# Reordering the start, the setup copies and the filler matmuls in the first stretch of a fused attention and expert kernel

**Profiler page.** The page is one execution under the profiler, slowest core; times in us unless marked ns, Lnnn a source line. Parts: engine busy times, 40 slices in busy tenths (PEclk is TensorE's granted clock), DMA queues, the critical chain, the costliest instruction groups (busy, mean ns, idle before and its releaser), DMA issues.

```text
span 644.7 us, 10312 instructions
## 1 busy us (share of the span) xinstructions
PE 602.9 (94%) x3253; PEld 433.8 (67%) x3253; DVE 438.5 (68%) x1286; ACT 268.2 (42%) x653; POOL 295.6 (46%) x576
## 2 busy tenths in 40 slices
PE   5988889899999999799999998799999998999998
PEld 2555536586789745587779764588679874676886
DVE  5878579667387679866287759866558746654463
ACT  2425065466333046466333136456434214574020
POOL 1718168864241348864232148874323047762000
PEclk9999998899999999999999999979999998999999
DMA  8910000000000000000000000000000000000000
GB/s 292 384 56 3 17 4 2 0 2 1 2 0 2 17 18 4 1 2 1 2 1 2 18 16 1 2 2 1 2 0 2 2 17 0 2 0 2 1 1 17
DMA packets 8729, 14.41 MB, mean 22 GB/s; under 512 B 908, under 2 KB 7372, under 8 KB 8420
## 3 DMA queue, kind: packets, MB, share of 16 engines
q1 hardware_dynamic: 8676, 13.76, 6.1%
HBM read 12.70 MB, written 1.05 MB: 21 GB/s over the span
## 4 chain that ended last, share of the span: by engine, by line
PE 68%; DVE 18%; POOL 5%; issue 5%; ACT 3%; DMA 1%; DVEq 0%; POOLq 0%; SPq 0%; ACTq 0%
PE bank L596 15%; PE bank L494 11%; PE ob L468 7%; PE bank L554 6%; PE bank L573 4%; PE tb L457 4%; PE bank L540 3%; DVE tt L937 3%; DVE ssq L1006 2%; PE bank L618 2%; PE bank L569 2%; PE bank L565 2%; DVE lr L928 2%; PE zb L449 2%; DVE m L1003 2%
## 5 line engine op out<-in xcount | busy, mean ns | idle before, releaser
L772 POOL TENSOR_SCALAR tt<-tt,gmn 128x256 f32<-128x256 f32 x128 | 81.6, 649 | 50.1 <-DVE gmn L937 49.5
L540 PE MATMUL bank<-wqkv_sb,hT 128*128 128x512 f32 x192 | 93.8, 625 | 0.8 <-ACT v_sb L680 0.8
L704 ACT ACTIVATE prob<-bank,sneg,rms 128x128 f32<-128x128 f32 (+1 forms) x128 | 64.0, 508 | 68.6 <-DVE sneg L1035 68.3
L494 PE MATMUL bank<-m,wgu_sb 128*128 128x128 f32 (+1 forms) x480 | 86.6, 330 | 0.7 <-DVE early L1082 0.6
L815 POOL TENSOR_TENSOR m<-early,rope_s 128x256 f32<-128x256 f32 x80 | 72.0, 923 | 29.5 <-ACT early L685 29.3
L831 POOL TENSOR_SCALAR prob<-prob,srcp 128x128 f32<-128x128 f32 (+1 forms) x128 | 54.2, 441 | 55.4 <-DVE srcp L1106 55.3
L494 PEld LDWEIGHTS bank<-m,wgu_sb 128*128 128x128 f32 x480 | 71.2, 191 | 8.6 <-DVE early L1082 2.0
L468 PEld LDWEIGHTS ob<-feat,gpT 128*128 128x128 f32 x512 | 63.7, 195 | 0.9 <-issue 0.5
L928 DVE SCALAR_TENSOR_TENSOR lr<-zs 128x512 f32<-128x512 f32 x64 | 49.8, 780 | 21.0 <-ACT zs L663 19.2
L468 PE MATMUL ob<-feat,gpT 128*128 128x33 f32 x512 | 63.6, 269 | 0.1
L554 PE MATMUL bank<-kT,qT 128*128 128x128 f32 (+1 forms) x256 | 62.3, 360 | 0.9 <-ACT prob L704 0.9
(11 more groups left out here) (161 smaller groups left out, 1069.9 us busy)
## 6 DMA issues: line engine op xcount, KB each, us to landing
wqkv_sb<-wqkv_dram SPq DMA_DIRECT2D x1, 3072.0 KB, 11.5
wgu_sb<-wgu_dram SPq DMA_DIRECT2D x2, 1408.0 KB, 10.9
wo_sb<-wo_dram SPq DMA_DIRECT2D x1, 2048.0 KB, 17.3
wd_sb<-wd_dram SPq DMA_DIRECT2D x1, 1408.0 KB, 15.8
xin<-x_dram SPq DMA_DIRECT2D x4, 256.0 KB, 2.8
out_dram<-rows SPq DMA_DIRECT2D x8, 128.0 KB, 1.7
rows<-gat_rows_dram SPq DMA_DIRECT2D x2, 256.0 KB, 2.9
cin<-ctxT_dram SPq DMA_DIRECT2D x4, 64.0 KB, 2.8
```

Of the source, the lines that this page charges most:

```text
L494: mm = pe.matmul(ps[:, m * N + c0:m * N + c1], wgu_sb[:, m, k, n * P:(n + 1) * P], tokT[:, k, c0:c1], start=(k == 0), stop=(k == KT - 1))
L540: mm = pe.matmul(ps[:, :], hT[:, k, t * P:(t + 1) * P], wqkv_sb[:, k, c * G * HD:(c + 1) * G * HD], start=(k == 0), stop=(k == KT - 1))
L704: ins = act.activation(prob[:, n % 5, i * nk:(i + 1) * nk], ps[:, i * nk:(i + 1) * nk], ACT.Exp, bias=sneg[:, n, i:i + 1], scale=rq(g, t, ...
L772: ins = pool.tensor_scalar(tt[:, k % 3, h, :], tt[:, k % 3, h, :], -1.0, gmn[:, k % 3, h:h + 1], ALU.mult, ALU.add)
```

**Starting point.**

- time, median of 3 runs: 645.02 us (644.83 to 646.51)
- profiled execution: time, span: 646.5 us, 644.7 us
- TensorE busy, share of the span: 602.9 us, 94%
- VectorE, ScalarE, GpSimd busy: 438.5, 268.2, 295.6 us
- granted TensorE clock, mean of the execution: 0.979
- granted TensorE clock, 70 to 80, 80 to 90, 90 to 100, 100 to 110 us: 0.98, 0.85, 0.83, 0.99
- chain that ended last: TensorE, VectorE, GpSimd, ScalarE: 68%, 18%, 5%, 3%

**Task.**

```python
feat = einsum('nf,hfo->hno', x, W)
e = leaky_relu(attn_self[:, :, None] + attn_neigh[:, None, :], 0.2)
e = e + MASK_VAL * (1.0 - adj)[None, :, :]
out = einsum('hnm,hmo->hno', softmax(e), feat) + b
x = x + gat(gat(ctx))                        # concat of heads, elu
h = rmsnorm(layernorm(x)); q, k, v = h @ wq, h @ wk, h @ wv
q, k = rope(rmsnorm(q)), rope(rmsnorm(k))
hidden = hidden + softmax(q k^T * scale, causal) v @ wo
x = x + hidden + sum_e top2(e) * (silu(tok @ wg[e]) * (tok @ wu[e])) @ wd[e]
```

**Modification.** The filler counts move (none at steps 39 and 40, two more at each of 41, 43 and 45), the two casts move from step 27 to step 38, ScalarE builds the first two pair rows of batch 0 before it evicts the features, and two increments that TensorE waits for at the start are signalled before the fills of `feat` and the other increments.

```diff
-TERMS1_AT, ROPE_AT = (14, 15), (25, 26, 27)
-WAKE = {1: 2, 2: 4, 5: 3, 6: 3, 7: 3, 8: 8, 18: 5, 20: 3, 22: 3, 24: 6, 28: 2, 29: 2, 30: 2, 31: 4, 41: 18, 43: 6, 45: 3}
-WAKE.update({s: 2 for s in tuple(range(9, 18)) + tuple(range(32, 41))})
+TERMS1_AT, ROPE_AT = (14, 15), (25, 26, 38)
+WAKE = {1: 2, 2: 4, 5: 3, 6: 3, 7: 3, 8: 8, 18: 5, 20: 3, 22: 3, 24: 6, 28: 2, 29: 2, 30: 2, 31: 4, 41: 20, 43: 8, 45: 5}
+WAKE.update({s: 2 for s in tuple(range(9, 18)) + tuple(range(32, 39))})
...
         def _(act):
+            def first_pairs(turn, heads):
+
+                act.wait_ge(pair_l_ready, turn + 1)
+                for h in heads:
+                    ins = act.activation(pair_r[:, h, :], partsT[:, :], ACT.Identity, bias=cst[0:KZ, C_ONE + h:C_ONE + h + 1],
+                                         scale=cst[0:KZ, C_PICK + h:C_PICK + h + 1])
+                    if h % 2:
+                        ins.then_inc(pair_r0_ready, 1)
+
             def gat(b, a):
 
                 q = SEQ[b]
                 for l in range(2):
+                    if a == PARTS_AT[l] and b == 0:
+                        first_pairs(l, range(0, 2))
                     if a == PARTS_AT[l]:
                         act.wait_ge(z_full, z_value(q, l, 0))
                         act.activation(feat[:, :, :, 0:FO], zb[:, :].rearrange("p (t h o) -> p t h o", t=T, h=H), ACT.Copy)\
                            .then_inc(z_free, 1)
                     if a == PAIRS_AT[l]:
-                        act.wait_ge(pair_l_ready, q * 2 + l + 1)
-                        for h in range(H // 2):
...
+                        first_pairs(b * 2 + l, range(0 if b else 2, H // 2))
...
             link(dve.tensor_copy(identb[:, :], ident))
+            dve.sem_inc(t_free, 1)
+            dve.sem_inc(setup_done, 1)
             for t in range(T):
                 link(dve.memset(feat[:, t, :, FO:FE], 1.0))
             dve.sem_inc(z_free, 1)
-            dve.sem_inc(t_free, 1)
             dve.sem_inc(o_free, 1)
...
             for k in range(BANKS):
                 dve.sem_inc(free[k], 1)
-            dve.sem_inc(setup_done, 1)
```

**Forecast.** In the first stretch no engine is full; a chain between engines bounds it, so shortening passes to the end. Terms 1.0 + 0.15 + 1.25 + 0.4 + 0.9 = 3.7 us, taken as 3.5: 641.5 us, range 640.2 to 643.5.

**After the run.** Change in run time: -0.49%.

| | before | after |
|---|---|---|
| median of 20 executions each, taken in the same sessions | 648.1 us (644.83 to 661.82) | 644.12 us (643.19 to 651.29) |
| profiled execution: time, span | 646.5 us, 644.7 us | 643.96 us, 642.2 us |
| TensorE busy; mean granted clock | 602.9 us; 0.979 | 604.1 us; 0.979 |

The ratio is 0.9951, 95% interval 0.9929 to 0.9972. It leaves out executions that were slow as a whole, and is not the ratio of the two medians. 0.0049 of 645.02 us is 3.2 us, and the interval reaches from 1.8 to 4.6 us. The kernel became faster by about the amount forecast (3.5 us), but the median of 644.12 us lies above the range of 640.2 to 643.5.

What follows compares the result with a forecast made beforehand.

Steps and rivals of the forecast that it cites:

- Copies and pair rows: Before the second layer's first leaky step: VectorE free 1.25 us sooner without setup copies, pair rows keeping operands ready; 1.25 us.
- Two fillers less ahead of the last products: Step 39, before the last head products: the two extra fillers there go, worth 0.4 us.
- The clock held over the first weight products: After the first turning: the clock holds, first weight products 3.00 us against 1.98 later, winning about 0.9 us.
- The start: Kernel start: TensorE begins about 6.6 us, not 7.80, chain gains 1.0 us; early pair rows start first pair product 0.15 sooner.
- The case in which the forecast saw the kernel become slower: Earlier arrival only lengthens TensorE's later waits, clock falls twice more, 1.5 us each beyond lost gains: about 647 us; chance 0.03.

**Why the prediction was near in the gain and wrong about the time.**

The change made the kernel faster, ratio 0.9951 (0.9929 to 0.9972), 3.2 us on a time of 645 us, where 3.5 us was forecast. But the median of 20 executions was 644.12 us, outside the forecast range of 640.2 to 643.5. The main cause of the gain, in the two profiled executions, is the second half of the first stretch: the second graph layer's first leaky step (VectorE's leaky relu) came 1.33 us sooner and the first four weight products ran at the full clock, 1.98 in place of 3.00 us. The span fell from 644.7 to 642.2 us, by as much as the first eviction of weight products moved (2.47 us). By time, the new counts of fillers (matmuls whose result nobody reads) are the part that is clear of noise: put in alone they gave 0.9956 (0.9921 to 0.9991), with the moved copies as well 0.9956 (0.9925 to 0.9987). The copies alone gave 0.9984 (0.9956 to 1.0012), the earlier start with the pair rows 1.0009 (0.9976 to 1.0041). These intervals overlap, so the times do not say what share each part has.

**Copies and pair rows (forecast 1.25 us): right in size up to the leaky step, and the two belong together.** From the second layer's pair operand (`pair_l`, which all its pair products read) to its first leaky step 5.45 us became 4.17, a gain of 1.28. With the two setup copies moved alone it became 4.74, because VectorE then waited 0.61 us for ScalarE; with the pair rows ahead of the features and the copies left, it stayed at 5.45. Each hides the other's wait. Of this 0.15 us was lost again behind it: with the copies and pair rows changed and the old filler counts kept, the last head products came 20.04 us after the leaky step in place of 19.89.

**Two fillers less ahead of the last products (forecast 0.4 us): right in kind, smaller in size.** From the leaky step to the reciprocal behind the last products, 19.89 us became 19.60 when the new filler counts were put in alone, and 19.90 when only the six added ones were. In the whole change it was 19.75 against 20.04 with the old counts. That is 0.29 us both times.

**The clock held over the first weight products (forecast 0.9 us): right in the profiled pair, 1.02 us,** but as a matter of odds. TensorE is idle twice around the transposes of `hn` ahead of the first weight products: 1.35 and 1.06 us before, 0.44 and 1.06 after. Over eight traces the clock fell there in three of four executions with the old fillers and in none of four with more of them. The one that held had 1.30 us of idle time and the old fillers, so a fall is not certain without them, and four executions do not show that it can't happen with them. The low rate after its first rise lasted 27 us in all both before and after (mean clock 0.979 in both), because a later fall was longer after the change; the profiled pair is a fall moved, not one saved. Over many executions the clock is higher with the new counts: its mean was 0.979 or more in 27 of 40 executions of the three kernels that had them (9 of 10 where they were the only change), and in 11 of 51 of the three that had the old ones (6 of 31 of the kernel before). That shows that the fillers keep the clock up more often; it does not show at which place. The means are 0.9797 with the new counts alone and 0.9744 before. The difference, 0.0053 of 645 us, is worth at most 3.4 us, an estimate from these clocks; the time fell by 0.0044, 2.8 us.

**The start (forecast 1.0 + 0.15 us to the end): this step failed.** TensorE did start 1.26 us sooner and GpSimd's first shift 0.99 us, but the second layer's terms, its first matmuls, only 0.05 us. With the early start and the pair rows alone it was the same: 1.0 us at 18 us, 0.07 at 41. The prediction held that no engine is full there and that what shortens the chain passes to the end. TensorE was busy for 9.97 of the 10 us from 10 to 20 us in the kernel before, 6.5 us of them with fillers, and until it reached its full rate they paced the chain: a step of one pair product and three fillers took 1.94 us at the low rate (16.45 less 14.51 in the trace of before) and 1.15 at the full one (19.47 less 18.32). For the same reason the first layer's two early pair rows gave 0.01 us and not 0.15: its first pair product came 2.30 us after its operand before and 2.29 after (13.98 less 11.68, 12.98 less 10.69), behind four fillers in both. The moment of the full rate did not come sooner with the start in the profiled pair. Five executions with the old start reached it at 16.1, 18.2, 18.3, 20.0 and 23.7 us, and the terms followed at 40.23, 41.02, 41.08, 41.97 and 43.72 us; three with the new start reached it at 16.9, 19.0 and 19.1 and the terms followed at 40.10, 40.95 and 40.97. So few and so scattered, they do not show whether the start shifts the moment by as much as 1 us on average. Between the first two old pairs and between the third and fourth, a straight line gives 40.5 us for 16.9 and 41.4 to 41.5 for 19.0 and 19.1, so at an equal moment the new start is worth 0.4 to 0.5 us (an estimate from these eight traces). That is near what the step times give: a lead of 1.0 us at 1.94 us a step is 0.6 us at 1.15 us a step. In the profiled pair the moment happened to come 0.9 us later after the change, and took that half too. That the later steps of the first layer took a share is not excluded; a kernel without its early fillers was not tried.

**The nearness of the gain is partly luck.** Without the start's 1.15 us the forecast terms sum to 2.55, and the profiled pair gained 2.5 us. The 3.2 us of many executions, anywhere from 1.8 to 4.6 us by its interval, does not confirm a sum of 3.7 of which a third did not arrive.

**The range and the level: this failed too.** The forecast set its gain off from 645.02 us, the median of three executions, when 20 of the kernel before had a median of 648.1 and only four of them were below 646. With the measured ratio 645.02 us would have become 641.9, inside the range. The same instructions from the first eviction to the end took 559.3 to 566.1 us in the eight traces, and the moment of the full rate moved the second layer's terms from 40.23 to 43.72 us with an unchanged start. A range of 3.3 us for the time was narrower than executions of one kernel lie apart. What spreads the part behind the eviction stays open: the clock alone does not order it, as the low rate lasted longer there in the kernel after (27 us, 562.7 us in all) than with the start and pair rows alone (24 us, 566.1 us).

The case in which the forecast saw the kernel become slower, with two more falls of the clock, did not come: the wait of TensorE before the transposes shrank, and the clock fell five times after its first rise in the trace after against six before. Its 647 us is also not the sum that it names, as two falls of 1.5 us with all gains lost put 645.02 at 648.0.

The Trainium skill, "TensorE: Matmul & The Clock Gate", Part 1, states that how many matmuls run at the low rate at a kernel's start differs from run to run. The traces agree: from the same first matmul at 7.8 us the full rate came anywhere between 16.1 and 23.7 us.

**What to carry to other kernels.**

Here a lead of 1.0 us, won before TensorE had reached its full rate, was worth 0.4 to 0.5 us at an equal moment of that rate (an estimate), and the moment itself lay up to 7.6 us apart between executions; ask of every early gain whether the stretch that follows is paced by TensorE at the low rate. Two waits that hide each other (here the setup copies of one engine and the pair rows of another) have to be removed together: alone the copies gave 0.71 us up to the leaky step and the pair rows nothing, together 1.28. When a kernel's clock falls at different places in different executions, forecast the ratio from intervals inside the trace, and give the time itself a range as wide as executions of the unchanged kernel lie apart. Three executions were too few here: their median was 645.02 us, that of 20 was 648.1.

**What the runs showed of the hardware.**

The moment at which TensorE reaches its full rate after an unchanged start lay between 16.1 and 23.7 us, and eight fillers took 1.90 or 3.54 us accordingly. In the second layer the clock fell for 3.4 us in three of eight traces (from 50.2, 50.7 and 53.1 us), with different parts of the change in each. The first drop at the transposes ahead of the first weight products lasted 3.4 us in two executions and 10.2 us in another, with the same fillers; it came with idle times of TensorE of 1.30 to 1.35 and 1.06 us around them, and stayed away once with 1.30 and 1.06. With six fillers more and four less in the first stretch and nothing else changed, the mean granted clock of an execution was 0.979 or more in 9 of 10 executions, against 6 of 31 without.
